# A decoder layer on one core: GpSimd's bias additions and head-sum splits, and projections and loads of the first and last group, placed anew

### Which function is being tuned?

```python
x = layernorm(x + self_attention(x, W))
x = layernorm(x + cross_attention(x, ctx, ctx, Wq, bq, Wk, bk, Wv, bv, Wo, bo))   # 16 heads of 64
x = layernorm(x + moe_ffn(x, W_shared, W_expert, W_gate, bias))

# cross attention, x and ctx (8, 512, 512):
q, k, v = heads(x @ Wq + bq), heads(ctx @ Wk + bk), heads(ctx @ Wv + bv)
att = softmax(q * scale @ k.T);  out = concat_heads(att @ v) @ Wo + bo
```

### What does the change do?

The first group's list of projections has Q3 one step later and halved, and V1+ ahead of Q0+. In the last group K3 stands ahead of O0, the value product of head 6's second tile is a step earlier, GpSimd splits the head sums at steps 4, 8 and 14 rather than 3, 10 and 12, and ScalarE makes the last head's high parts in step 14 ahead of the feed-forward copies. The bias additions of the two first feed-forward inputs are spread over steps 8 and 14 of a group and 2 and 6 of the next, beginning a group earlier; they stood in steps 0 to 3 of the last two groups. VectorE scales the first input at steps 1, 5, 8 and 10 rather than 5, 9, 11 and 13. The load of the expert weights waits for Q2 rather than V3.

```diff
@@ -765,11 +765,11 @@
     PROLOGUE = [("V", 0, 0), ("K", 0, 0), ("Q", 0, 0), ("V", 0, 1), ("K", 0, 1), ("Q", 0, 1)]
     NEXT = ["V0+", "K0+", "Q0+", "V1+", "K1+", "V2+"]
     MIDDLE = ["Q1", "K2", "Q2", "V3", "O0", "O1", "K3", "Q3", "O2", "O3"] + NEXT
-    FIRST = ["V2", "K2", "", "V3", "", "Q2", "K3", "Q3", "", ""] + NEXT
-    LAST = ["Q1", "", "V3", "K2", "Q2", "O0", "K3", "Q3", "", "O1", "", "O2", "", "O3", "", ""]
-
-
-    HALVED = {0: (5,), GROUPS - 1: (2, 9, 11, 13)}
+    FIRST = ["V2", "K2", "", "V3", "", "Q2", "K3", "", "Q3", "", "V0+", "K0+", "V1+", "Q0+", "K1+", "V2+"]
+    LAST = ["Q1", "", "V3", "K2", "Q2", "K3", "O0", "Q3", "", "O1", "", "O2", "", "O3", "", ""]
+
+
+    HALVED = {0: (5, 8), GROUPS - 1: (2, 9, 11, 13)}
 
     def item_of(g, name):
         if not name:
@@ -825,6 +825,8 @@
 
         n, half = divmod(step, 2)
         tiles = [(n - 1, 1)] if half else [(n - 2, 2), (n - 2, 3), (n - 1, 0)]
+        if g == GROUPS - 1 and n == HH - 1:
+            tiles = [] if half else tiles + [(n - 1, 1)]
         return [x for x in (tile_of(g, *tile) for tile in tiles) if x]
@@ -970,9 +972,6 @@
         if item and item[0] in "KQV":
             letter, G, j = item
             sp.wait_ge(proj_mm, made(*item))
-            if letter == "V" and j == 3 and G % NB == NB - 1:
-                if last:
-                    me.after.sync_expert()
             n = PAIRS * G + j + 1
             if letter in "KQ" and n < PAIRS * GROUPS:
                 pair = n // (PAIRS * NB) * PAIRS + n % PAIRS
@@ -980,6 +979,8 @@
                     load_pair(wk, wkparts, pair, wk_loaded)
                 else:
                     load_pair(wq, wqparts, pair, wq_loaded)
+            if letter == "Q" and j == 2 and last:
+                me.after.sync_expert()
             if letter == "Q" and j == 3 and last:
                 me.after.sync_bias()
                 me.after.sync_shared()
@@ -1043,13 +1044,17 @@
         nc.gpsimd.tensor_tensor(op[:, LO, j, :], osum[:, j % 2, :], as_f32(op[:, HI, j, :]),
                                 ALU.subtract).then_inc(op_lo, 1)
 
-    OUT_AT = {10: 0, 12: 1}
+    OUT_AT, LAST_OUT_AT = {10: 0, 12: 1}, {8: 0, 14: 1}
+
+    ADD_AT = {(GROUPS - 3, 8): (0, 0), (GROUPS - 3, 14): (0, 1), (GROUPS - 2, 2): (0, 2), (GROUPS - 2, 6): (0, 3),
+              (GROUPS - 2, 8): (1, 0), (GROUPS - 2, 14): (1, 1), (GROUPS - 1, 2): (1, 2), (GROUPS - 1, 6): (1, 3)}
 
     BULK = {3: [("v", (0, 1))], 4: [("v", (2, 3))], 10: [("o", (0, 1))], 11: [("o", (2, 3))], 6: [("c", 0), ("c", 1)], 7: [("c", 2), ("c", 3)], 8: [("x", 0), ("x", 1)], 9: [("x", 2), ("x", 3)]}
 
     def pool_group(g):
         for step in range(STEPS):
-            if step == 3 and g:
+            last = g == GROUPS - 1
+            if step == 3 and g and not last:
                 split_out(g - 1, PAIRS - 1)
             if landed_head(g, step):
                 for k in range(FLIPPED):
@@ -1058,8 +1063,10 @@
                 norm_tile(*tile)
             if step == 0 and g:
                 split_out(g - 1, PAIRS - 2)
-            if step in OUT_AT:
-                split_out(g, OUT_AT[step])
+            if step == 4 and last:
+                split_out(g - 1, PAIRS - 1)
+            if step in (LAST_OUT_AT if last else OUT_AT):
+                split_out(g, (LAST_OUT_AT if last else OUT_AT)[step])
             if g in WEIGHT_GROUPS and 7 <= step < 7 + K:
                 me.after.pool_split(WEIGHT_GROUPS.index(g), step - 7)
             if g == WEIGHT_GROUPS[0] and step == 6:
@@ -1067,10 +1074,11 @@
             if g == GROUPS - 1 and step == 9:
                 pool.wait_ge(proj_mm, made("K", g, 3))
                 me.after.pool_gate()
-            if g >= GROUPS - 2 and step < T:
-                if step == 0:
+            if (g, step) in ADD_AT:
+                u, i = ADD_AT[g, step]
+                if u == i == 0:
                     pool.wait_ge(held.bo_loaded, 16)
-                add_bo(nc, held, g - GROUPS + 2, 0, [step])
+                add_bo(nc, held, u, 0, [i])
 
     def gpsimd_all():
         for t in range(LEAD):
@@ -1169,7 +1177,7 @@
         last = g == GROUPS - 1
         for step in range(STEPS):
             item, tiles, head = SCHEDULE[g][step], ahead(g, step), head_done(g, step)
-            if landed_head(g, step):
+            if landed_head(g, step) and not (last and step == STEPS - 1):
                 for k in range(FLIPPED):
                     flip_hi_tile(*landed_head(g, step), k)
             if item and item[0] != "O":
@@ -1192,6 +1200,8 @@
             if g == GROUPS - 2 and step == 8:
                 held.norm2.root(nc, 0)
             if last and step == STEPS - 2:
+                for k in range(FLIPPED):
+                    flip_hi_tile(*landed_head(g, STEPS - 1), k)
                 act.wait_ge(wo_mm, T * g)
                 me.after.turn_hi(0, 0, (0, 1), first_bank)
 
@@ -1305,7 +1315,7 @@
             norm2.inverse(nc, 0)
 
     def norm_last(step):
-        held.norm2.scale(nc, held.x2[:, 0, :, :], held.x2[:, 0, :, :], {5: [0], 9: [1], 11: [2], 13: [3]}.get(step, []))
+        held.norm2.scale(nc, held.x2[:, 0, :, :], held.x2[:, 0, :, :], {1: [0], 5: [1], 8: [2], 10: [3]}.get(step, []))
 
     def vector_group(g):
         last = g == GROUPS - 1
```

### What did one profiled run look like?

One profiled execution on the slowest core, in us unless ns is written; L12 is line 12 of the kernel. 1 busy time (PEld: TensorE's weight loads), 2 busy tenths in 40 slices (PEclk: granted clock), 3 DMA queues, 4 the chain that ended last, 5 costly groups with the idle time before them and its releaser, 6 DMA issues.

```text
span 1875.7 us, 28846 instructions
## 1 busy us (share of the span) xinstructions
PE 1847.2 (98%) x8863; PEld 1524.0 (81%) x8863; DVE 1573.4 (84%) x3386; ACT 1160.8 (62%) x2461; POOL 1042.6 (56%) x1108
## 2 busy tenths in 40 slices
PE   9999999989999999999999999999999999999998
PEld 8888888768888888888888888888888877678887
DVE  6676666788888998989889888998989899958887
ACT  5544554466777776776767777776777777622221
POOL 2322234245567676656656566666655667746773
PEclk9999999999999999999999999999999999999999
DMA  5777787975759686585786858676586776522121
GB/s 224 275 291 279 281 309 272 316 258 182 249 163 316 207 270 221 158 263 155 256 259 180 279 154 272 185 228 221 155 266 178 252 221 218 153 78 90 58 79 68
DMA packets 200920, 400.39 MB, mean 213 GB/s; under 512 B 18112, under 2 KB 82112, under 8 KB 198592
## 3 DMA queue, kind: packets, MB, share of 16 engines
q1 hardware_dynamic: 164720, 329.08, 53.7%
q10 hardware_dynamic: 36048, 69.48, 11.3%
HBM read 211.31 MB, written 88.08 MB: 160 GB/s over the span
## 4 chain that ended last, share of the span: by engine, by line
PE 90%; DVE 6%; ACT 1%; DMA 1%; POOL 1%; issue 1%; ACTq 0%; POOLq 0%; DVEq 0%
PE a_proj L1419 17%; PE a_turned L1419 17%; PE a_av L1458 11%; PE a_score L1432 11%; PE a_proj L48 9%; PE a_proj L1842 5%; PE a_av L1842 5%; PE a_score L48 3%; PE a_av L48 3%; PE a_turned L1442 3%; PE a_proj L1442 3%; DVE all_negmax L1232 1%; DMA all_second_buffer<-x1T_scratch 1%; DVE c_squares L1288 1%; PE a_score L1817 1%
## 5 line engine op out<-in xcount | busy, mean ns | idle before, releaser
L1020 POOL TENSOR_SCALAR c_prob<-c_prob,all_rden 128x512 f32<-128x512 f32 x512 | 352.1, 695 | 497.4 <-DVE all_rden L1238 497.4
L1098 ACT ACTIVATE c_prob<-a_score,all_negmax 128x512 f32<-128x512 f32 x512 | 347.9, 685 | 193.4 <-DVE all_negmax L1232 190.3
L1232 DVE TENSOR_REDUCE all_negmax<-a_score 128x1 f32<-128x512 f32 x512 | 328.9, 684 | 94.3 <-PE a_score L1432 94.2
L1027 POOL TENSOR_TENSOR c_landing<-c_landing,c_flip_hi 128x512 fp32r<-128x512 f32 x250 | 318.1, 1294 | 7.4 <-ACT c_flip_hi L1148 7.4
L1288 DVE STREAM_TRANSPOSE c_squares<-c_prob 128x256 f32<-128x256 f32 x500 | 292.2, 622 | 2.7 <-POOL c_prob L1020 2.5
L1432 PE MATMUL a_score<-c_ks,c_qs 128*128 128x512 f32 x1024 | 277.1, 392 | 7.7 <-ACT c_prob L1098 7.0
L1432 PEld LDWEIGHTS a_score<-c_ks,c_qs 128*128 128x128 f32 x1024 | 190.1, 188 | 54.2 <-ACT c_prob L1098 7.2
L1458 PE MATMUL a_av<-c_pt,c_vs 128*128 128x512 f32 x512 | 158.9, 392 | 0.0
L343 POOL TENSOR_SCALAR s_prob<-s_prob,s_rden 128x512 f32<-128x512 f32 x32 | 22.2, 693 | 227.6 <-DVE s_rden L515 227.6
L1148 ACT CAST c_flip_hi<-c_landing 128x512 fp32r<-128x512 f32 x250 | 143.3, 625 | 2.2 <-issue 2.1
L1419 PE MATMUL a_turned<-all_second_buffer,c_wq 128*128 128x512 f32 x552 | 140.3, 403 | 3.9 <-DMA all_second_buffer<-x1T_scratch 3.9
(11 more groups left out here) (230 smaller groups left out, 4053.1 us busy)
## 6 DMA issues: line engine op xcount, KB each, us to landing
c_landing<-c_squares SPq DMA_DIRECT2D x500, 128.0 KB, 2.7
c_wk<-wk_scratch SPq DMA_DIRECT2D x64, 512.0 KB, 3.9
c_wq<-wq_scratch SPq DMA_DIRECT2D x64, 512.0 KB, 4.6
c_ks<-c_ks SPq DMA_DIRECT2D x128, 256.0 KB, 3.6
all_first_buffer<-ctxT_scratch ACTq DMA_DIRECT2D x60, 512.0 KB, 7.9
all_second_buffer<-x1T_scratch ACTq DMA_DIRECT2D x60, 512.0 KB, 6.9
ctxT_scratch<-s_csp SPq DMA_DIRECT2D x8, 2048.0 KB, 7.4
c_y<-y_steps_scratch SPq DMA_DIRECT2D x16, 1024.0 KB, 5.6
```

Of the source, the lines that this page charges most:

```text
L1020: nc.gpsimd.tensor_scalar(prob[:, n % 2, i, :], prob[:, n % 2, i, :], rden[:, n % 2, i:i + 1], 1.0, ALU.mult, ALU.mult).then_inc(p_ready, 1)
L1027: nc.gpsimd.tensor_tensor(whole, as_f32(whole), by_square(as_f32(flip_hi_part[:, k, :])), ALU.subtract).then_inc(flip_lo, 1)
L1098: nc.scalar.activation(prob[:, n % 2, i, :], spsum[:, i % 2, :], ACT.Exp, bias=negmax[:, n % 2, i:i + 1], scale=1.0, accum_out=den[:, n % ...
L1232: nc.vector.tensor_reduce(negmax[:, n % 2, i:i + 1], spsum[:, i % 2, :], AX.X, ALU.max, negate=True).then_inc(smax, 1)
```

### What were the times without the change?

| | |
|---|---|
| time, median of 3 runs | 1879.73 us (1879.31 to 1880.47) |
| the profiled execution: time, span | 1877.74 us, 1875.7 us |
| busy: TensorE, VectorE, ScalarE, GpSimd | 98%, 84%, 62%, 56% |
| TensorE idle, 320 to 440 us (the first group lies in it) | 11.0 us |
| TensorE idle, 440 to 1480 us | 0.4 us |
| TensorE idle, 1480 to 1680 us (the last two groups and the turn to feed-forward) | 9.5 us |
| VectorE busy, 1600 to 1640 us | 37.8 of 40 us |
| the scores behind Q2 in the first group (at 392.3 us) waited for VectorE's low part of q | 0.65 us |

### What did the forecast say?

TensorE was taken to bound the kernel, with only gaps in the first and last groups to win: 5.5 plus 3.6 us is 9.1 us, less 0.7 us kept back, so 1879.7 - 8.4 = 1871.3 us, range 1868.3 to 1875.3.

### What happened to the run time?

Run time stayed within half a per cent, down by 0.34%.

| | before | after |
|---|---|---|
| time, median of 5 runs | 1879.73 us (1879.03 to 1880.47) | 1870.40 us (1869.57 to 1877.30) |
| ratio, 95% interval | | 0.9966 (0.9952 to 0.9979) |
| profiled execution: time, span | 1877.74, 1875.7 us | 1871.99, 1870.0 us |
| TensorE idle, 320 to 440 us | 11.0 us | 9.3 us |
| TensorE idle, 440 to 1480 us | 0.4 us | 1.1 us |

The medians lie 9.3 us apart and the means 8.0 us, as one of the five runs took 1877.3 us; the ratio says 6.4 us (3.9 to 9.0), and the two profiled executions are 5.7 us apart in span. Since the number of matmuls is the same, both traces can be laid beside each other by the number of the matmul.

A forecast was written before the change was run, and what follows sets the result against it.

The forecast's parts named there:

- 0.7 us kept back: Whole change: 0.7 us taken off the summed gain of 9.1 us for waits elsewhere, as VectorE is nearly full in the last group.
- the first term: First group, TensorE's gaps between 320 and 440 us: the new list of projections gains 5.5 us together.
- the second: Last group, TensorE's gaps after 1480 us: the new order gains 3.6 us together.
- the size of Q0+'s wait: First group: Q0+ waits 3.36 us for x, then slower matmuls; V1+ ahead starts it about 5 us later, winning 4.9 us.
- Half of Q3 in the empty step: First group, step 8: half of Q3 fills most of the 1.24 us wait for the exponentials, gaining 1.2 us.
- The loss of 0.6 us: First group: Q0+ directly ahead of the step that scores with it, as Q2 was, loses 0.6 us.
- The bias addition ahead of the low parts: Last group, step 1: removing one 1.29 us addition ahead of the low parts pays 1.2 us of their 1.20 us wait.
- The split behind the low parts of step 13: Last group: moving the 0.62 and 1.26 us split behind these low parts shrinks the 2.27 us wait by 1.9 us.
- The split moved from step 10 to step 8: Last group: the moved split delays the low parts of step 9, about 1 us lost.
- the tail: Last group's end: the earlier high parts of the last head are worth about 0.7 us.
- one fall of the clock in the last group: Last group, behind the 2.27 us wait: avoiding the short stretch at a lower clock gives about 0.8 us more.
- The way to a slower kernel: x loads slip with Q0+, winning nothing; both moved splits delay low parts, with clock falls: some 1885 us; slower 0.03.

### Why was the prediction right in its total, and wrong in two of its terms?

The main cause of the gain is the new order in the last groups (GpSimd's bias additions and splits, K3 ahead of O0, the earlier value product, ScalarE's high parts, VectorE's scaling): alone it made the kernel 5.4 us faster (ratio 0.9971, 0.9960 to 0.9983), as TensorE waits less there for what the other engines prepare: its waits between 1575 and 1665 us come to 7.7 us in the trace of before and 4.6 us with this part. The first group's new list alone made it 2.6 us faster (0.9986, 0.9976 to 0.9997). Together that is 8.1 us, beside 9.3 us between the medians and 6.4 us (3.9 to 9.0) by the ratio. The forecast was 1871.3 us, the median 1870.4 us. But it had 5.5 us in the first group and 3.6 us in the last, with 0.7 us kept back: the first term was more than twice too large and lies outside what that part alone measured (0.6 to 4.5 us), the second was too small by a third, though inside its interval (3.2 to 7.5 us). Their errors cancel, so that the total came so near is in part luck.

**The first group: the step that failed is the size of Q0+'s wait.** The forecast took the wait for x from the trace of before, 3.36 us and 1.6 us more in the slower matmuls behind it, as what every execution pays. The other kernels that kept the old list show that it was a bad draw. These are TensorE's waits for loads between 395 and 430 us, first the kernel with the whole last part, then the one with only the bias additions moved, and last the last part without ScalarE's and the value product's new order:

```profile
PE a_turned L1429 <- DMA all_second_buffer<-x1T_scratch: 3.1, 1, 3.1
...
PE a_turned L1429 <- DMA c_wq<-wq_scratch: 0.8, 1, 0.8
```

```profile
PE a_turned L1423 <- DMA all_first_buffer<-ctxT_scratch: 2.1, 2, 1.4
...
PE a_turned L1423 <- DMA all_second_buffer<-x1T_scratch: 1.2, 1, 1.2
```

```profile
PE a_turned L1425 <- DMA all_second_buffer<-x1T_scratch: 0.7, 1, 0.7
...
PE a_turned L1425 <- DMA all_first_buffer<-ctxT_scratch: 0.6, 2, 0.3
```

In seven executions with the old list the wait for x was 3.4, 3.1, 2.9, 1.5, 1.2, 0.7 and 0 us. The last piece of x landed between 420.6 and 423.5 us in them, and TensorE came to it at different times: where it waited 1.2 us it had lost 2.1 us to the context before, and where it waited 0 us the clock had fallen at 408 us already. So the wait alone isn't the loss. Laid beside the trace of before by matmul number, from 339 to 458 us these seven gain between -0.1 and 3.6 us on it, 1.4 us in the mean, with the very same list; the three executions with the new list gain 3.0, 3.8 and 4.1 us, 3.6 us in the mean (and the one with V1+ and Q0+ changed alone 2.3 us). The difference, 2.2 us, agrees with the 2.6 us in time. One trace gives the mechanism of such a wait, not its mean.

The mechanism was right: in no execution with V1+ ahead did Q0+ wait for x in the first group, and the clock didn't fall there. Part of the gain went into a wait that the forecast didn't have: V0+, which stands in the same step in both lists, waited for the context 2.1, 1.6 and 1.8 us with the new list, 1.3 us with V1+ and Q0+ changed alone, and 0, 0, 0, 0, 0.5, 0.6 and 2.1 us with the old one. So the old list has this wait too, in some executions, and the new one has it in all three. In the trace of after the last piece of the context took 10.7 us to land, before 8.4 us, issued 0.2 us later. Putting the 1.25 MB that are issued behind it (y and the output bias) four steps later left the wait at 1.8 us, so they aren't its cause; what is stays open.

**Half of Q3 in the empty step** was to give 1.2 us. With V1+ and Q0+ changed alone, Q3 whole, the kernel was 2.8 us faster (0.9985), no less than with the whole list. The wait for the exponentials that it was to fill was 1.20 us after 1.24 us: ScalarE had waited for VectorE's maxima, and these came no earlier (begun at 399.56 us, before at 399.46 us). **The loss of 0.6 us** from Q0+ standing directly ahead of its scores didn't come: behind Q0+ at 425.60 us the scores of the next step wait for nothing.

**The last group: the single waits were sized well, what hangs on them wasn't.** The bias addition ahead of the low parts was to give 1.2 us; that wait of 1.20 us is gone, and the additions alone gave 2.1 us (0.4 to 3.8). The split behind the low parts of step 13 was to take 1.9 us off 2.27 us; 0.67 us are left in the whole change, and 1.0 us where VectorE's scaling keeps its old place. The split moved from step 10 to step 8 was to cost 1 us in low parts: where VectorE's scaling keeps its old place they are waited for 0.93 and 0.96 us at step 10 and in the kernel before not at all, so that price was right. In the whole change it is 0.34 us, behind a wait for the exponentials that has grown by 0.9 us for another reason, below. Laid beside the trace of before by matmul number, the stretch from 1560 to 1660 us, in which all these waits lie, gives gains near those in time (the fall of the clock in the trace of before is part of each but the one with GpSimd's order and K3, which has a fall of its own): 5.1 us with the whole last part (5.4 us in time), 4.7 us with the scaling put back (5.4 us), 2.9 us without the tail (2.4 us; the tail is ScalarE's high parts of the last head ahead of the feed-forward copies, and the earlier value product), 2.1 us with the splits put back (1.9 us), 2.1 us with GpSimd's new order and K3 alone (2.8 us) and 2.1 us with the bias additions alone (2.1 us). But the forecast reckoned one fall of the clock in the last group, and counted the terms one by one. Two things were missing:

- Waits of TensorE from 1.0 to 3.4 us were followed by a fall of the granted clock to half (1.2 of 2.4 GHz) in some executions and not in others, with the same code. The fall near 1640 us is in the trace of before behind 2.27 us, in another kernel behind 1.02 us, and absent in the kernel with the bias additions alone, which waited the same 2.3 us there. The fall near 1584 us is absent in the trace of before and present in three others with the same last group. The mean granted clock of the runs was 0.9974 before, 0.9993 with the last part alone, and 0.9992 with the whole change; of 1879 us the first difference is worth up to (0.9993 - 0.9974) x 1879 = 3.6 us, out of the 5.4 us gained. With the scaling put back the same 5.4 us came with a smaller difference (0.9986 against 0.9973, 2.4 us), so the clock's share is known only roughly. It was 0.9976 with the first group's list alone, so there little of the gain is from the clock. The Trainium skill says in "TensorE: Matmul & The Clock Gate", "What's actually happening", that a gate passes only part of the clock's pulses according to how busy TensorE has been recently, and knows two levels; these traces agree, with 0.5 and 1.0 as the only values granted.
- The parts of the new order hang on one another. The last part without the tail gave 2.4 us (0.9987), without the new places of the splits 1.9 us (0.9990), with both 5.4 us; the tail was forecast at 0.7 us. GpSimd's whole new order with K3 ahead of O0, without the tail, gave 2.8 us (0.9985). In the traces the tail removes a wait of 1.02 us for VectorE's low part and 0.77 us for GpSimd's, and brings one of 0.85 us for the feed-forward parts: about 1 us. Why the runs show 3 us for it, with intervals of about 1.8 us on each side, isn't settled; the mean clock of the runs (0.9984 without the tail, 0.9993 with it) would pay up to 1.7 us of it. That the splits and the tail need each other isn't shown: with the splits put back a new wait of 2.08 us for the exponentials stood at step 10, and the difference of four gains on which it would rest is known only to some 4 us.

VectorE's earlier scaling, for which the forecast had no price, gives nothing: with it put back the last part was still 5.4 us faster (0.9971). It makes that wait at step 10. One scaling stands ahead of the maxima there, and the wait is longer by nearly what it takes: 0.5 us without it, 0.93, 1.40 and 2.08 us where it took 0.54, 1.00 and 1.67 us. The first of these is the whole last part alone, the second the kernel after, the third has the splits put back:

```profile
1621.69 0.54 DVE L120 TENSOR_SCALAR all_x<-all_x,all_norm_mean,all_norm_r 128x512 f32<-128x512 f32 x1
```

```profile
1617.53 1.00 DVE L120 TENSOR_SCALAR all_x<-all_x,all_norm_mean,all_norm_r 128x512 f32<-128x512 f32 x1
```

```profile
1616.98 1.67 DVE L120 TENSOR_SCALAR all_x<-all_x,all_norm_mean,all_norm_r 128x512 f32<-128x512 f32 x1
```

The way to a slower kernel (x slipping as far as Q0+ does) didn't come about: x landed by 421.8 us, 3.8 us ahead of Q0+.

### What carries over to other kernels?

Before a wait for a DMA is priced from one trace, look at the same wait in other executions of the same code: here, with the DMA engines 0.97 busy or more between 395 and 430 us, it was anything between 0 and the 3.4 us that were read. Price an idle gap of the limiting engine with the clock that may fall behind it, and as a chance: taking it out can pay more than the gap. And where operations of several engines stand ahead of one another in a chain of waits, moving one changes what another costs: judge them together, then take them out one by one, and look in each trace for a wait that the taking out has made.

### What did the runs show of the hardware?

- The granted clock falls behind gaps of TensorE as short as 1.0 to 1.2 us, at least once before the end of the span in eight of the eleven traces, and where the code was the same it fell in one execution and not in another. Twelve matmuls behind such a fall took 4.57 us where 3.00 us is usual.
- In one execution (the last part without the new places of the splits) the clock fell at 408 us with no wait for a load there at all, only waits of 1.2 and 0.9 us for the exponentials and one of 0.6 us for GpSimd:

```profile
395.00:430.00 35.00, 32.27 (x146) 25.61 (x145) 31.67 (x64) 25.64 (x55) 19.80 (x24) 0.95 0.98 330
```

- The same VectorE operation, the scaling of 128x512 elements, took from 0.54 to 1.67 us. All its cases over 1.2 us lie beside GpSimd's subtractions: in the one of 1.67 us GpSimd was busy for its whole length, 1.28 us of it with one subtraction, and VectorE ended 0.3 us after that one did.
- The same program's time differs by some 5 us from run to run (1876.92 to 1882.09 us in 28 runs of before on one chip). The mean granted clock goes with it: the five runs of before at a mean clock of 0.999 took 1877.7 us in the mean, the five at 0.996 took 1881.1 us.
